# A graph network's attention layers: the first one makes its mask pieces a chunk ahead, and exponentials and count products become five blocks wide

## The diff under test

The mask stage of its own goes. In the first attention layer five pieces are made in its prelude, and each group of five source blocks (`q`) makes the piece that the next chunk needs: test, transposes, scaling, and the maximum taken from the piece itself, in five operations of 640 columns; the mask is still written to DRAM for layers two and three. In all three layers the exponential and the count product are one operation on five source blocks (3200 columns), the ring has 15 slots, and the product of a group stands behind the shifts of the next. Work for the next layer moves to the ends of groups. Some buffers move, so that the new ones fit.

```diff
-TRING = 6
-LAG = 4
+TRING = 3 * CHUNK
...
-        present = w_ring[:, 0:PIECE].bitcast(bf16)
         mask_stage = mask_slabs[:, 0:2 * PIECE]
+        present = mask_slabs[:, 2 * PIECE:3 * PIECE]
...
# SyncE
+            sp.wait_ge(S("added"), 2 * GROUPS)
+            raw_in(0)
+            for m in range(CHUNK):
+                raw_in(m + 1)
+                diagonal_out(m)
+                mask_out(m)
+            counts_in(0)
+            counts_in(1)
+            for g in range(BLOCKS):
+                m = g + CHUNK
+                if m + 1 < BLOCKS:
+                    raw_in(m + 1)
+                if m < BLOCKS:
+                    diagonal_out(m)
+                counts_in(g + 2)
+                if m < BLOCKS:
+                    mask_out(m)
...
# ScalarE
                     copy_XT_chunk(n, c)
                     copy_h_chunk(n, c)
+                    if n == 0:
+                        scale_mask(c)
                     copy_as_row(n, c)
                 copy_dst_rows(n, 0)
                 for c in range(CHUNK):
-                    for b in range(BLOCKS):
-                        t = (n * CHUNK + c) * BLOCKS + b
-                        act.wait_ge(S("gshifted"), t + 1)
-                        A.activation(w_slot(t), w_slot(t), ACT.Relu, bias=node_col(n, 3)[:, b:b + 1])\
-                            .then_inc(S("gexp"), 1)
-                        act.wait_ge(S("gexp"), 2 * t + 1)
-                        A.activation(w_slot(t), w_slot(t), ACT.Exp, scale=-1.0).then_inc(S("gexp"), 1)
-                        if c < CHUNK - 1 and b == 22:
+                    for q in range(CHUNK):
+                        m = (n * CHUNK + c) * CHUNK + q
+                        for b in range(q * CHUNK, (q + 1) * CHUNK):
+                            t = (n * CHUNK + c) * BLOCKS + b
+                            act.wait_ge(S("gshifted"), t + 1)
+                            A.activation(w_slot(t), w_slot(t), ACT.Relu, bias=node_col(n, 3)[:, b:b + 1])\
+                                .then_inc(S("gclamped"), 1)
+                        act.wait_ge(S("gclamped"), CHUNK * (m + 1))
+                        A.activation(w_group(m), w_group(m), ACT.Exp, scale=-1.0).then_inc(S("gexp"), 1)
+                        if n == 0 and c < CHUNK - 1:
+                            scale_mask(m + CHUNK)
+                        if c < CHUNK - 1 and q == 4:
                             copy_dst_rows(n, c + 1)
-                        if c and b == 5:
+                        if c and q == 1:
                             copy_out_T(n, c - 1)
...
# VectorE
+            def largest_in_piece(m):
+
+                q = m % CHUNK
+                dve.wait_ge(S("mask_scaled_a"), m + 1)
+                dve.wait_ge(S("mask_scaled_v"), m + 1)
+                dve.wait_ge(S("gas_row"), q + 1)
+                reached(dve, S("masked"), m)
+                for b in range(CHUNK):
+                    w = slice(b * CHUNK * P, (b + 1) * CHUNK * P)
+                    at = BLOCKS + b * CHUNK + q
+                    i = V.tensor_tensor_reduce(out=masked[:, w], in0=staged(m)[:, w],
+                                               in1=as_rows[0][:, q * CHUNK * P:(q + 1) * CHUNK * P],
+                                               op0=ALU.add, op1=ALU.max, scale=1.0, scalar=-3e38,
+                                               accum_out=seg_max[:, at:at + 1])
+                i.then_inc(S("masked"), 1)
...
+            def weigh(m):
+
+                dve.wait_ge(S("gexp"), m + 1)
+                dve.wait_ge(S(f"counts_in{m % SLABS}"), 16 * (m // SLABS + 1))
+                V.tensor_tensor(w_group(m), w_group(m), slab(count_slabs, m, PIECE), ALU.mult)\
+                    .then_inc(S("weighted"), 1)
...
+                    for m in range(CHUNK):
+                        find_present(m)
+                        columns(n, m)
+                        scale_mask(m)
+                        largest_in_piece(m)
...
                 for c in range(CHUNK):
-                    for b in range(BLOCKS):
-                        t = (n * CHUNK + c) * BLOCKS + b
-                        shift(t)
-                        if c < CHUNK - 1:
-                            if b % CHUNK == 0:
-                                largest(n, (c + 1) * CHUNK + b // CHUNK)
-                            if b == 21:
-                                dst_columns(n, c + 1)
-                        if t - LAG >= first:
-                            weigh(t - LAG)
+                    for q in range(CHUNK):
+                        m = (n * CHUNK + c) * CHUNK + q
+                        ahead = c < CHUNK - 1
+                        if ahead and n == 0:
+                            find_present(m + CHUNK)
+                        for b in range(CHUNK):
+                            shift(m * CHUNK + b)
+                        if ahead and n:
+                            largest(n, m % BLOCKS + CHUNK)
+                            if q == CHUNK - 1:
+                                dst_columns(n, c + 1)
+                        if ahead and n == 0:
+                            scale_mask(m + CHUNK)
+                            largest_in_piece(m + CHUNK)
+                            if q == CHUNK - 1:
+                                dst_columns(n, c + 1)
+                        if m > n * BLOCKS:
+                            weigh(m - 1)
...
# TensorE
                 for c in range(CHUNK):
+                    for q in range(CHUNK):
+                        if n == 0 and c < CHUNK - 1:
+                            turn_mask(c * CHUNK + q + CHUNK)
+                        if c < CHUNK - 1 and q == 4:
                             turn_dst(n, c + 1)
-                        if c and b == 1:
+                        if c and q == 1:
                             turn_out(n, c - 1)
                         if c and n < 2:
-                            if b == 4:
+                            if q == 2:
                                 turn_X(n + 1, c - 1)
-                            if b == 6:
                                 make_h(n + 1, c - 1)
-                            if b == 9:
+                            if q == 3:
                                 turn_as(n + 1, c - 1)
+                        if c or q:
+                            sum_group(n, c - (q == 0), (q - 1) % CHUNK)
+                sum_group(n, CHUNK - 1, CHUNK - 1)
```

More of the change, by code:

```diff
@@ L150, in gnn_kernel @@
         mask_slabs = carve(SLABS * NP_ // 2).bitcast(bf16)
-        node_h2 = carve(BLOCKS * (F + 2))
-        out_T = carve(2 * CHUNK * P)
-        masked = carve(NP_ // 2).bitcast(bf16)
-        present = w_ring[:, 0:PIECE].bitcast(bf16)
         mask_stage = mask_slabs[:, 0:2 * PIECE]
+        present = mask_slabs[:, 2 * PIECE:3 * PIECE]
         lane = sb("lane", [P, P])
@@ L189, in gnn_kernel, with late_carve @@
         parts = xt_area[:, :].bitcast(bf16)
-        acc = sb("acc", [P, (BLOCKS + GS - 1) * ACC0])
+        late = sb("late", [P, (BLOCKS + GS - 1) * ACC0 + OWN_ROWS * GS * F + (HOTS + 2) * GS * P // 2])
+        late_at = [0]
+        def late_carve(cols):
+            a = late[:, late_at[0]:late_at[0] + cols]
+            late_at[0] += cols
+            assert late_at[0] <= late.shape[1]
+            return a
+        acc = late_carve((BLOCKS + GS - 1) * ACC0)
+        rows_ring = late_carve(OWN_ROWS * GS * F)
+        hot_ring = late_carve(HOTS * GS * P // 2).bitcast(bf16)
+        hot_T = late_carve(2 * GS * P // 2).bitcast(bf16)
+        late_at[0] = 0
+        node_h2 = late_carve(BLOCKS * (F + 2))
+        out_T = late_carve(2 * CHUNK * P)
+        masked = late_carve(NP_ // 2).bitcast(bf16)
+        raw_counts = late_carve(2 * PIECE // 2).bitcast(u16)
         node_h = sb("node_h", [P, BLOCKS * (F + 2)])
@@ L199, in gnn_kernel @@
         idx_ring = sb("idx_ring", [P, RING * GS], i32)
-        rows_ring = sb("rows_ring", [P, OWN_ROWS * GS * F])
-        hot_ring = sb("hot_ring", [P, HOTS * GS * P], bf16)
-        hot_T = sb("hot_T", [P, 2 * GS * P], bf16)
         node_cols = sb("node_cols", [P, 2 * 4 * BLOCKS])
@@ L307, in slab, with w_group, raw, staged @@
             return ring[:, m % SLABS * w:(m % SLABS + 1) * w]
+        def w_group(m):
+            return w_ring[:, m % 3 * PIECE:(m % 3 + 1) * PIECE]
+        def raw(m):
+            return raw_counts[:, m % 2 * PIECE:(m % 2 + 1) * PIECE]
+        def staged(m):
+            return mask_stage[:, m % 2 * PIECE:(m % 2 + 1) * PIECE]
         def w_slot(t):
@@ L519, in _, with raw_in, diagonal_out @@
             sp.wait_ge(S("pairs_out"), 16 * SUPERS)
[L521 to L525, removed]
+            def raw_in(m):
+                reached(sp, S("present"), m - 1)
+                if m >= 2 and (m - 2) % (CHUNK + 1) == 0:
+                    sp.wait_ge(S("diagonal_out"), 16 * ((m - 2) // (CHUNK + 1) + 1))
+                sp.dma_start(raw(m), pair_counts[:, m * PIECE:(m + 1) * PIECE])\
+                    .then_inc(S(f"raw_in{m % 2}"), 16)
```

(148 more changed lines are left out.)

2 lines of the change are left out of this document (removed).

## What the kernel has to compute

```python
def _gat_conv(x, src, dst, W, a_src, a_dst, b, n_nodes):
    h = x @ W
    alpha_s = h @ a_src
    alpha_d = h @ a_dst
    e = alpha_s[src] + alpha_d[dst]
    e = jnp.where(e > 0, e, NEG_SLOPE * e)
    m = jax.ops.segment_max(e, dst, num_segments=n_nodes)
    m = jnp.where(jnp.isfinite(m), m, 0.0)
    ex = jnp.exp(e - m[dst])
    s = jax.ops.segment_sum(ex, dst, num_segments=n_nodes)
    alpha = ex / (s[dst] + 1e-16)
    out = jax.ops.segment_sum(alpha[:, None] * h[src], dst, num_segments=n_nodes)
    return out + b
...
h = jax.nn.relu(_gat_conv(x, src, dst, W1, a1s, a1d, b1, n))
h = jax.nn.relu(_gat_conv(h, src, dst, W2, a2s, a2d, b2, n))
return _gat_conv(h, src, dst, W3, a3s, a3d, b3, n)
```

## The kernel as it stood

| | us |
|---|---|
| median of three runs | 3218.52 |
| lowest, highest | 3213.43, 3253.33 |
| the profiled execution's own time | 3218.43 |
| its span | 3216.5 |
| VectorE busy | 2141.6 (67%) |
| TensorE busy | 1798.2 (56%) |
| ScalarE busy | 1093.0 (34%) |
| GpSimd busy | 1023.5 (32%) |

### One profiled run, no edit

How to read it: one execution, slowest core, us unless ns; L and a number is a source line. 1 busy time by engine, 2 the same in 40 slices (tenths; PEclk the granted TensorE clock), 3 DMA queues, 4 the chain that set the end, 5 groups by cost and what they waited for, 6 DMA issues and landing times.

```text
span 3216.5 us, 39745 instructions
## 1 busy us (share of the span) xinstructions
PE 1798.2 (56%) x11159; PEld 1091.9 (34%) x11160; DVE 2141.6 (67%) x3697; ACT 1093.0 (34%) x1850; POOL 1023.5 (32%) x952
## 2 busy tenths in 40 slices
PE   2015667676688963054444444444667566665666
PEld 1003445454465432033333333342333223332222
DVE  5476555555576554177777776326888788888898
ACT  2001112121122021033333332333666466656666
POOL 4702666666612217677777730000000000000000
PEclk8555555555566575556555556665777777787788
DMA  3100111111100041122222212873332333333331
GB/s 106 26 0 9 25 26 25 25 24 26 25 12 1 0 166 45 41 62 82 62 82 61 82 51 92 286 276 123 123 123 92 133 123 123 112 139 117 123 124 60
DMA packets 106220, 259.74 MB, mean 81 GB/s; under 512 B 45142, under 2 KB 61207, under 8 KB 103199
## 3 DMA queue, kind: packets, MB, share of 16 engines
q1 hardware_dynamic: 77855, 228.41, 19.9%
q0 software_dynamic: 28160, 28.89, 4.6%
HBM read 179.30 MB, written 77.90 MB: 80 GB/s over the span
## 4 chain that ended last, share of the span: by engine, by line
PE 31%; DVE 29%; issue 14%; another core or an unknown queue 13%; ACT 4%; DMA 3%; DVEq 3%; POOL 1%; SPq 1%; ACTq 0%
PE PS L1893 8%; DVE arena L1431 7%; DVE arena L1453 6%; DVE arena L1463 4%; DVE arena L1345 4%; PE PS L1746 3%; PE PS L1783 3%; PE PS L1787 3%; PE PS L1681 2%; PE PS L1678 2%; DMA arena<-pair_counts 2%; PE PS L1649 1%; PE PS L1763 1%; DVEq L364 1%
## 5 line engine op out<-in xcount | busy, mean ns | idle before, releaser
L1345 DVE TENSOR_TENSOR arena<-iota_bf,arena 128x1280 bf16<-128x1280 bf16 x220 | 318.4, 1489 | 274.7 <-PE PS L1787 132.9
L1893 PE MATMUL PS<-arena,node_h 128*65 128x320 f32 x1000 | 390.1, 536 | 195.4 <-DVE arena L1463 194.6
L884 ACT ACTIVATE arena<-arena,node_cols 128x640 f32<-128x640 f32 x375 | 309.3, 825 | 259.8 <-DVE arena L1453 259.2
L1453 DVE SCALAR_TENSOR_TENSOR arena<-arena,node_cols 128x640 f32<-128x640 f32 x375 | 329.6, 881 | 95.1 <-PE PS L1893 81.6
L641 POOL DMA_INDIRECT rows_ring<-src_rows,idx_ring x260 | 275.0, 1058 | 291.9 <-DVE nB L1255 135.2
L1783 PE MATMUL PS<-zero_pairs,ident_bf 128*128 128x512 bf16 x330 | 128.6, 524 | 419.9 <-issue 263.9
L641 POOL DMA_INDIRECT rows_ring<-rel_rows,idx_ring x260 | 300.6, 1156 | 186.0 <-issue 94.0
L1463 DVE TENSOR_TENSOR arena<-arena 128x640 f32<-128x640 f32 x375 | 306.0, 819 | 0.0
L1893 PEld LDWEIGHTS PS<-arena,node_h 128*65 128x65 f32 x1000 | 151.1, 167 | 415.7 <-DVE arena L1463 305.8
L887 ACT ACTIVATE arena<-arena 128x640 f32<-128x640 f32 x375 | 276.3, 737 | 12.0
L1431 DVE CUSTOM_DVE_ANT_0 arena<-arena 128x3200 bf16<-128x3200 bf16 x75 | 261.5, 3486 | 8.4 <-ACT arena L856 6.6
(11 more groups left out here) (294 smaller groups left out, 3171.1 us busy)
## 6 DMA issues: line engine op xcount, KB each, us to landing
arena<-pair_counts SPq DMA_DIRECT2D x100, 800.0 KB, 4.5
arena<-edge_mask SPq DMA_DIRECT2D x75, 800.0 KB, 6.1
pair_counts<-arena SPq DMA_DIRECT2D x22, 1600.0 KB
edge_mask<-arena SPq DMA_DIRECT2D x25, 800.0 KB, 5.2
rel_rows<-arena SPq DMA_DIRECT2D x25, 512.0 KB, 2.6
arena<-attr_parts SPq DMA_DIRECT2D x440, 6.0 KB
rows_ring<-src_rows,idx_ring POOLq DMA_INDIRECT x260
rows_ring<-rel_rows,idx_ring POOLq DMA_INDIRECT x260
```

Source lines behind the costliest of these rows:

```text
L884: A.activation(w_slot(t), w_slot(t), ACT.Relu, bias=node_col(n, 3)[:, b:b + 1])\
L1345: i = V.tensor_tensor(pair_hot(k, a).rearrange("p (s c) -> p s c", s=CSTEP), iota_bf[:, 0:P].unsqueeze(1).to_broadcast([P, CSTEP, P]), ind ...
L1453: V.scalar_tensor_tensor(out=w_slot(t), in0=rows[:, CHUNK * P:], scalar=node_col(n, 2)[:, b:b + 1], in1=rows[:, 0:CHUNK * P], op0=ALU.min, ...
L1893: i = T.matmul(bank(c % 2 * 2 + half, 0, 320, F + 1), node_hs[n % 2][:, b * (F + 2):b * (F + 2) + F + 1], w_slot(t)[:, half * 320:(half + ...
```

## On the chip

New time over old: 1.0069, so slower.

The kernel after takes 3239.76 us (median of 42 runs, 3222.39 to 3279.72), the kernel before in the same sessions 3214.42 us. The ratio is 1.0069, 95% interval 1.0059 to 1.0079: slower by about 0.7%. The forecast was 3188 us, range 3150 to 3222.

A forecast was written before the change was run, and what follows sets the result against it. The prediction took VectorE to set the pace in the attention layers. 132 us saved in the prelude, about 130 lost in the first layer and about 30 gained in the later two led to 3188 us, range 3150 to 3222.

The forecast's parts named there:

- The prelude: Before the first layer's first shift: mask stage removed, five pieces made at about 13 us each, first shift 132 us earlier.
- The first layer: Twenty groups make their piece inside, 18.9 us each against about 11.1 of work and 1.3 of waiting before; about 130 lost.
- The five split maxima: First layer, on VectorE in each group: the maximum of a piece in five operations, put at 4.75 us.
- the chain through ScalarE's exponential: First-layer group: ScalarE scales the piece only behind its own exponentials, a wide one about 2.7 us, scaling 2.0.
- The later layers: Layers two and three: a gain of 15 to 19 us for each, about 30 in all.
- The mechanisms named for the gain: Later layers: five 0.735 us products become one of about 3.4; fifteen ring slots remove most of 82 us waited for TensorE.
- The other side: First-layer groups: sum, transposes and scaling queue behind each product, 21 us a group, near 3230 us; no separate chance given.

## Review

### Why the prediction was wrong

The forecast took three steps: the prelude saves 132 us, the first layer gives back about 130, and the later layers gain 15 to 19 us each, about 30 together. (From 3218.5 us these terms add up to about 3186, not quite the 3188 that was stated.) The first two held. The third failed, and it alone put the time outside the range: with -30 us in place of the measured +32.8, the other measured terms would give about 3177.

**The main cause of the outcome.** The 0.7% is what remains of three large terms: -132.4 us from the mask stage that went, +123.2 us in the first attention layer, mostly VectorE standing still for the piece of the same group, and +32.8 us in layers two and three, where the loads of mask rows come too late for their maxima. With those loads issued one destination block earlier and nothing else changed, the changed kernel took 3144.5 us, 2.5% below the kernel before; with the first layer's maximum taken one group later and nothing else changed, 3164.1 us, 1.5% below. Either order alone would have made the change a gain.

**The prelude: right.** Five pieces in the prelude, the first shift 132 us earlier: it came 132.4 us earlier, counted from the layer norm ahead (at 2082.88; 2081 was forecast).

**The first layer: right in mechanism, and in size partly by luck.** The forecast had each group stand still until its own piece is scaled, behind the group's exponential, 18.9 us a group. The twenty groups, with what stands between them, take 376.4 us (first shifts at 2082.88 and 2459.24), 18.8 each, and the layer grew by 123.2 against about 130. Two parts were off, in opposite directions. The five split maxima follow each other at 0.745 us, 3.7 in all and not 4.75. And the forecast followed the chain through ScalarE's exponential only, while the transposes of a piece also stand behind TensorE's sum of the previous group, 7.49 us in one group; the two chains end within half a microsecond of each other there (transposes at 2200.47, the exponential at 2200.17). Over the layer ScalarE's scaling waited for the transposes 11 times, 8.4 us in all; that the chain left out of the forecast cost so little was luck. VectorE's waits for the transposes and for ScalarE's scaling are 70.0 and 39.0 us of the layer. From the layer's first shift to its last product, VectorE's idle time grew from 34 us (268.6 of 303 us busy before) to 118 us (306.8 of 425), its work by 38 us. That these waits and not the moved work make most of the growth is shown by taking the maximum one group later: with the same work the layer took 76.6 us less.

**The later layers: the step that failed.** "I take 15 to 19 us for each of the two layers, about 30 in all": they lost 12.8 and 20.0 us. The mechanisms named for the gain were there: ahead of the shifts VectorE's idle time fell by 80 us over the three layers, and the wide product is cheaper. With each mask row loaded one destination block earlier, the two layers take 311.5 and 274.5 us against 341.3 and 302.3 before, a gain of 29.8 and 27.8, even more than forecast. What the forecast put at nothing, without looking at it, is a wait for SyncE's loads; SyncE runs its own list in order. In that list the change put the count load of the group two further on in place of the group's own, so that it waits for a wide product that has only just ended, and left the mask row's load behind it. The row's maximum is due 4.06 us after that product, when five shifts are done, though the slab, the buffer for that row, had been free since the maximum two groups earlier. The row lands 6.1 us after its issue, and 36 of the 40 maxima that stand inside the groups of these two layers waited, 82.7 us together.

The slow landing is not new. In layer two of the kernel before, the loads went out in the same order, and the view of transfers has the same times for them (KB each, median us to landing):

```profile
arena<-pair_counts SPq DMA_DIRECT2D x22, 800.0 KB, 4.4
arena<-edge_mask SPq DMA_DIRECT2D x20, 800.0 KB, 6.1
```

But there a row went out about a group ahead of its use: the one issued at 2625.06 could serve the maximum at 2640.64 at the earliest, 15.6 us later, and none waited.

```profile
2625.06 0.43 SPq L559 DMA_DIRECT2D arena<-edge_mask  x1
...
2626.90 3.48 DVE L1431 CUSTOM_DVE_ANT_0 arena<-arena 128x3200 bf16<-128x3200 bf16 x1
...
2640.64 3.48 DVE L1431 CUSTOM_DVE_ANT_0 arena<-arena 128x3200 bf16<-128x3200 bf16 x1
```

The Trainium skill's page "DMA: Bandwidth & Descriptors", section "Anatomy of one DMA — SWDGE (gpsimd) path", states that DMA engines do not wait on semaphores, any wait being done by the issuing sequencer before dispatch. The trace agrees for SyncE's loads: in one group of layer two the counts were issued at 2689.32, when the product that began at 2685.81 had ended, and the row 0.38 us behind them, although the row's own slab had been free since 2658.4.

**Why the row took 6.1 us.** It went second: with the row ahead of the counts, released by the same product, it landed in 4.3 us, the wait shrank to 11.0 us and the kernel took 3163.8 us. The Trainium skill's page "DMA: Bandwidth & Descriptors", section "Queues, rings and completion order", states that each DMA engine consumes a ring's descriptors in ring order, though a later one may finish its write before an earlier one. The trace agrees on the order: whichever of the two loads went first landed in 4.3 to 4.4 us, the second in 5.8 to 6.1.

**The other side.** The way to a slower kernel that the forecast named was a queue of sum, transposes and scaling in the first layer, 21 us a group, 3230 us. The time came near that number, but not that way: the groups took 18.8 us, and the time went over in layers two and three.

What stays open: whether the two orders' gains add up was not run; nor was the wide product with the count load at its old place, so what width and place each do to the loads is not told apart. And the profiled execution with early rows was 5.6 us ahead of the changed kernel's already at the last layer norm before the attention, which no edit touched.

### What to carry to other kernels

When operations are made wider, or moved a group ahead or behind, write down for each load what releases it, what stands ahead of it in its issuing engine's list, and when its reader is due; a load behind another's wait inherits that wait, and the saving of the wide operation can go into it. Where two loads are issued together, put the one that is due first in front, or give it one more step of lead. And when work of a separate stage is put inside a loop, an engine that runs in order needs other work of the loop between asking for the result and using it: here taking the maximum one group later was worth 76.6 us of the first layer with the same instructions.

### What the runs showed of the hardware

Of two 800 KB loads issued 0.4 us apart by one engine, the first landed in 4.4 us and the second in 6.1; swapping them gave 4.3 and 5.8 in the new order, and a wait of 82.7 us fell to 11.0 by that swap alone. A product of 3200 columns took 3.49 us where five of 640 columns, at the 0.735 us at which they follow each other, take 3.7: what the wide form saves by itself is small, 0.2 to 0.3 us a group, beside what the order of the loads behind it cost.
